# Scores of both query tiles and values of both parts issued together in the wide attention stages

### What does this kernel compute?

```python
# wide causal self attention (L2_attn): 16 heads of 64, B=4, N=256, D=128
# wide cross attention (L0_xattn with LoRA and image tokens, L3_xattn), context 512 x 96
q = split_heads(query @ w_q); k = split_heads(ctx @ w_k); v = split_heads(ctx @ w_v)
scores = jnp.einsum('bhqd,bhkd->bhqk', q, k) * SCALE
attn = jax.nn.softmax(scores, axis=-1)
out = merge_heads(jnp.einsum('bhqk,bhkd->bhqd', attn, v)) @ w_out + b_out
...
x = x + _L0_attn_ref(_layernorm(x, axis=-1), L0_attn_W, L0_attn_b)
x = x + _L0_xattn_ref(_layernorm(x, axis=-1), ctx_768, ...)
...
x = x + _L2_attn_ref(_layernorm(x, axis=-1), L2_attn_Q, L2_attn_K, L2_attn_V, L2_attn_O)
...
x = x + _L3_xattn_ref(_layernorm(x, axis=-1), ctx_768, ...)
x = x + _L3_ffn_ref(_layernorm(x, axis=-1), ...)
```

### What does the change do?

TensorE's program in the wide stages is reordered; the programs of the other engines are as before. In every even half step TensorE makes the scores of both query tiles of a batch (four matmuls), in odd ones none; in the causal stage the four masks follow. In a cross stage the values of both parts come together at the half step where those of the second part stood; the first part's are thereby one half step later. In the causal stage the values, which have one part, stay where they were. Fills, flips and output projections keep their half steps.

```diff
--- before.py
+++ after.py
@@ -900,29 +900,32 @@
                                 v.chunk.mm(proj[:, :], n).then_inc(in_filled.sem, 1)
 
                     def step(s, i, live):
-                        pair, g, qt = half_at(s, 0, live)
-                        if pair is not None:
-                            n, r = i + pair, 2 * g + qt
-                            if r % 4 == 0:
-
-                                wait_in(n, ("q", r // 4))
-                            if r % span == 0:
-
-                                wait_in(n, ("k", r // span))
-
-                            pe.wait_ge(exped.sem, exped.at(n, 4 * (g - 1) + 2 * qt + 2))
-                            nk, t = nk_of(qt), QT * g + qt
+                        pair, g, half = half_at(s, 0, live)
+                        if pair is not None and half == 0:
+                            n = i + pair
+                            if g % 2 == 0:
+
+                                wait_in(n, ("q", g // 2))
+                            if 2 * g % span == 0:
+
+                                wait_in(n, ("k", 2 * g // span))
                             k0 = g * (M if cross else N)
-                            for h in range(2):
-                                rows = pair_rows(h)
-                                last = nc.tensor.matmul(scores[:, 2 * qt + h, 0:nk], qM[rows, 0, t * P:(t + 1) * P], kT[rows, k0:k0 + nk],
-                                                        start=True, stop=cross)
-                                if cross:
-                                    last.then_inc(scored.sem, 1)
+                            for qt in range(QT):
+
+                                pe.wait_ge(exped.sem, exped.at(n, 4 * (g - 1) + 2 * qt + 2))
+                                nk, t = nk_of(qt), QT * g + qt
+                                for h in range(2):
+                                    rows = pair_rows(h)
+                                    last = nc.tensor.matmul(scores[:, 2 * qt + h, 0:nk], qM[rows, 0, t * P:(t + 1) * P], kT[rows, k0:k0 + nk],
+                                                            start=True, stop=cross)
+                                    if cross:
+                                        last.then_inc(scored.sem, 1)
                             if not cross:
-                                for h in range(2):
-                                    nc.tensor.matmul(scores[:, 2 * qt + h, nk - P:nk], ident16[:, :], masks16[:, CAUSAL, :],
-                                                     start=False, stop=True).then_inc(scored.sem, 1)
+                                for qt in range(QT):
+                                    nk = nk_of(qt)
+                                    for h in range(2):
+                                        nc.tensor.matmul(scores[:, 2 * qt + h, nk - P:nk], ident16[:, :], masks16[:, CAUSAL, :],
+                                                         start=False, stop=True).then_inc(scored.sem, 1)
                         for c in range(2):
                             pair = at_step(s, out_steps[c], live)
                             if pair is not None:
@@ -947,20 +950,20 @@
                                             c0 += P
                                     last.then_inc(flipped.sem, 1)
                         fill(s, i, live, True)
-                        for p, part in enumerate(parts):
-                            pair, g = part_at(s, VALUES, p, live)
-                            if pair is not None:
-                                n = i + pair
+                        pair, g = part_at(s, VALUES, NP_ - 1, live)
+                        if pair is not None:
+                            n = i + pair
+                            if 2 * g % span == 0:
+                                wait_in(n, ("v", 2 * g // span))
+
+                            pe.wait_ge(heads_moved.sem, heads_moved.at(n, g))
+
+                            pe.wait_ge(out_emptied.sem, out_emptied.at(n, g // 2))
+                            v0 = g * (KT if cross else QT)
+                            for p, part in enumerate(parts):
                                 for h in range(2):
                                     pe.wait_ge(moved[h].sem, moved[h].at(n, NP_ * g + p + 1))
-                                if p == 0:
-                                    if 2 * g % span == 0:
-                                        wait_in(n, ("v", 2 * g // span))
-
-                                    pe.wait_ge(heads_moved.sem, heads_moved.at(n, g))
-
-                                    pe.wait_ge(out_emptied.sem, out_emptied.at(n, g // 2))
-                                c0, v0 = 0, g * (KT if cross else QT)
+                                c0 = 0
                                 for j, q0 in part:
                                     w = (QT - q0) * P
                                     for h in range(2):
```

### Where does the old version spend its time?

One profiled execution on the slowest core, in us unless ns is written; L12 is line 12 of the kernel. 1 busy time (PEld: TensorE's weight loads), 2 busy tenths in 40 slices (PEclk: granted clock), 3 DMA queues, 4 the chain that ended last, 5 costly groups with the idle time before them and its releaser, 6 DMA issues. The chain is left out here.

```text
span 2822.1 us, 57927 instructions
## 1 busy us (share of the span) xinstructions
PE 2514.6 (89%) x20585; PEld 1603.7 (57%) x20585; DVE 1779.7 (63%) x4074; ACT 1535.3 (54%) x4979; POOL 1364.0 (48%) x1981
## 2 busy tenths in 40 slices
PE   6899978988989988978559999789999999999997
PEld 3555544645655655645444555356666666666665
DVE  4566665545656755555564555577887787878784
ACT  1455534722756755633224555357766776777664
POOL 0344442401536633320003444388877887788772
PEclk8899997998998999999768999899999999999998
DMA  3000000010000010000010000101010101101000
GB/s 71 1 1 1 1 9 1 2 34 15 2 5 1 2 34 1 1 7 1 8 29 1 1 1 1 55 17 39 20 47 20 35 24 32 35 24 47 20 26 7
DMA packets 45711, 47.85 MB, mean 17 GB/s; under 512 B 11947, under 2 KB 31413, under 8 KB 45430
## 3 DMA queue, kind: packets, MB, share of 16 engines
q1 hardware_dynamic: 45430, 44.18, 5.7%
HBM read 31.05 MB, written 0.52 MB: 11 GB/s over the span
## 5 line engine op out<-in xcount | busy, mean ns | idle before, releaser
L1033 DVE TENSOR_REDUCE negmax<-scores 128x1 f32<-128x508 f32 (+4 forms) x512 | 212.5, 467 | 213.8 <-PE scores L918 182.6
L1013 POOL TENSOR_TENSOR l_xattn_probs<-l_xattn_probs,rowinv 128x512 f32<-128x512 f32 x128 | 130.4, 1040 | 421.1 <-DVE rowinv L1025 421.1
L2273 ACT ACTIVATE net_probs<-bank,net_negmax 128x96 f32<-128x96 f32 x768 | 251.7, 341 | 105.1 <-DVE net_negmax L2409 104.0
L1013 POOL TENSOR_TENSOR lora_probs<-lora_probs,rowinv 128x508 f32<-128x508 f32 (+1 forms) x256 | 149.6, 618 | 247.3 <-DVE rowinv L1025 247.3
L2327 POOL TENSOR_TENSOR net_rope<-net_rope,net_sin_parts 128x512 f32<-128x512 f32 x192 | 244.7, 1274 | 10.5 <-DVE net_sin_parts L2379 10.5
L2335 POOL TENSOR_TENSOR net_probs<-net_probs,net_inverse 128x384 f32<-128x384 f32 x192 | 159.0, 828 | 140.1 <-DVE net_inverse L2405 140.1
L2348 POOL TENSOR_TENSOR net_rope<-net_rope,net_head_inv 128x512 f32<-128x512 f32 x192 | 201.5, 1050 | 7.5 <-POOL net_head_inv L1880 0.9
L124 DVE COPY turned<-flip 128x512 f32<-128x512 f32 (+3 forms) x280 | 163.1, 583 | 66.4 <-PE flip L945 52.3
L739 DVE TENSOR_REDUCE negmax<-scores 128x2 f32<-128x256 f32 (+2 forms) x192 | 157.7, 822 | 71.4 <-PE scores L647 42.0
L918 PE MATMUL scores<-kT,qM 64*128 64x512 f32 (+2 forms) x768 | 191.2, 575 | 6.1 <-ACT kT L122 2.5
L986 ACT ACTIVATE lora_probs<-scores,negmax 128x508 f32<-128x508 f32 (+1 forms) x256 | 117.8, 472 | 139.9 <-DVE negmax L1033 139.0
(11 more groups left out here) (435 smaller groups left out, 6508.4 us busy)
## 6 DMA issues: line engine op xcount, KB each, us to landing
net_w_qkv<-in_L_ffn_Wqkv SPq DMA_DIRECT2D x12, 768.0 KB, 6.0
net_vals_between<-net_vals SPq DMA_DIRECT2D x48, 192.0 KB, 2.5
net_w_out<-in_L_ffn_Wo SPq DMA_DIRECT2D x6, 512.0 KB, 4.2
net_vals_between<-net_vals SPq DMA_DIRECT2D x48, 64.0 KB, 2.0
moe_w<-in_L_ffn_w13T SPq DMA_DIRECT2D x8, 256.0 KB, 2.8
net_w<-in_L_ffn_W SPq DMA_DIRECT2D x6, 341.0 KB
moe_w<-in_L_ffn_w2T SPq DMA_DIRECT2D x8, 128.0 KB, 2.3
ctx_tok<-in_ctx SPq DMA_DIRECT2D x1, 768.0 KB, 6.6
```

Of the source, the lines that this page charges most:

```text
L1013: last = nc.gpsimd.tensor_tensor(own, own, rowinv[:, u * tail + w:u * tail + w + 1].to_broadcast([P, k1 - k0]), ALU.mult)
L1033: last = nc.vector.tensor_reduce(negmax[:, u * tail + w:u * tail + w + 1], scores[:, 2 * qt + h, k0:k1], AX.X, ALU.max, negate=True)
L2273: last = nc.scalar.activation(prob_blocks(g)[:, w, :], score_blocks(g)[:, w // 2, w % 2, :], ACT.Exp, bias=maxima[:, g % 4, w:w + 1], accu ...
```

### What were the times without the change?

| | |
|---|---|
| time, median of 3 | 2811.66 us (2810.72 to 2820.9) |
| profiled execution, its own time | 2823.85 us |
| its span | 2822.1 us |
| TensorE (PE) busy | 2514.6 us, 89% |
| VectorE (DVE) busy | 1779.7 us, 63% |
| ScalarE (ACT) busy | 1535.3 us, 54% |
| GpSimd (POOL) busy | 1364.0 us, 48% |
| first cross stage, 180 to 385 us: PE busy | 197.88 of 205 us |
| wide causal stage, 1050 to 1215 us: PE busy | 153.75 of 165 us |
| second cross stage, 1510 to 1785 us: PE busy | 268.82 of 275 us |

### What was expected?

TensorE was taken to set the pace in the wide stages. 41 (V copy) - 23 (joins) - 15 (qM copy) - 12 (causal) = -9 us, near 2803 us; a saved tile switch made it 2800 us, range 2778 to 2828.

### What happened to the run time?

Change in run time: +0.9%.

The changed kernel takes 2840.99 us (median of 4), the one before in the same comparison 2816.28 us: a ratio of 1.009, 95% interval 1.0064 to 1.0115. It is 25 us, 0.9%, slower.

A forecast was written before the change was run, and what follows sets the result against it.

The forecast's parts named there:

- new waits for the V copy: Cross stages: the kT fill must wait for VectorE's V copy, 0.85 us each, 48 times, adding 41 us.
- the gain of the joined groups: Cross stages: 4 fewer scores and values groups each per head pair, 64 x (0.20 + 0.16) = 23 us saved.
- the waits for the qM copy that it gave back: Cross stages: TensorE's waits for ScalarE's qM copy, 10.0 and about 7.8 us, shrink by 15 us.
- the causal stage: Wide causal stage: loses 32 scores changes (6 us) and some waits for turned and exp, about 12 us saved.
- That TensorE sets the pace and every wait of it counts in full: Wide cross and causal stages: TensorE's groups follow without a gap, so group lengths and new waits count in full.
- the way to a slower kernel that the prediction named: Merged groups keep their fixed cost, V copy waits stay: 41 - 15 - 5, about 2833 us; slower by over 0.5%: 0.19.
- The 3 us taken off for a switch back to full tiles: Wide stages: a switch back to full tiles is saved too, lowering the forecast from near 2803 to 2800 us.
- the turned copies: Cross stages: ScalarE's and VectorE's turned copies of the first part wait a values group longer, no stall expected.

### Why was the prediction wrong?

The kernel became 0.9% slower, 2841 against 2816 us. The main cause is that TensorE, which sets the pace of these stages, got new waits that its moved groups used to cover, above all for VectorE's V copy. Before, other groups stood between the V fill and the kT fill; now the kT fill comes at once and must wait until the V fill has been copied out of the one PSUM bank that both use. That happens 48 times in the two cross stages and costs 0.87 us each time, 42 us, where the joined groups save 24 us.

The proof is that with either half of the change alone one group is left between the V fill and the kT fill, and the kernel is faster than before (with the cross scores joined alone 2783.09 us, ratio 0.9885; with the cross values joined alone 2806.15 us, ratio 0.9966), while both halves in the cross stages together are slower (2827.04 us, ratio 1.0041). The time of a head pair in steady work, which the clock does not blur, shows by how much. The scores alone save 1.67 and 1.76 us per pair in the two stages, the values alone 0.60 us in both; together they cost 1.04 and 0.95 us. So 3.3 us per pair come from the combination. Three waits for the V copy make 2.6 us of it, and one new wait of the kT fill for the qM copy 0.7 us: that is all of it, within rounding.

The prediction was 2800 us, 12 us below the kernel before, as the sum of four terms: new waits for the V copy, the gain of the joined groups, the waits for the qM copy that it gave back, and the causal stage. The first two were right. The other two failed: the causal stage, 26 us off, and the waits for the qM copy, 11 us off, about the whole miss of 37 us. Point by point:

- That TensorE sets the pace and every wait of it counts in full was right. The stages lost busy time and grew by their waits: the first cross stage has 8 us less of busy TensorE, 16 us more of idle TensorE, and is 8.0 us longer.
- The wait for the V copy, forecast as 48 x 0.85 = 41 us, was right in place, number and size. The profile notes 48 waits with 37.6 us of idle time; with the V fills of two batches put ahead of the flips two waits per pair went and the pair became 1.74 us shorter, so that each wait costs 0.87 us and all of them 42 us.
- The gain of the joins, forecast as 64 x (0.20 + 0.16) = 23 us, was right: 0.21 and 0.16 us by the timeline, 24 us. That the merged groups keep their fixed cost, the way to a slower kernel that the prediction named, did not happen. The 3 us taken off for a switch back to full tiles had no row behind them, and the joins gave nothing beyond the 24 us.
- The wait for the qM copy was forecast to give back 15 us. The old waits, those of the V fill, did shrink, from 12.3 to 4.7 us in one stage and from 6.9 to 0.7 us in the other, 14 us in all. (For the second stage the prediction took 7.8 us from a row of the weight load; the matmuls themselves waited 6.9 us in the whole stage.) But the same copy is also needed by the kT fill of half step 7, which had a scores group ahead of it; without it TensorE waits 0.69 us there in every pair, 5.5 us per stage against 0.7 us before, and the net gain was about 4 us. This step looked at the pair of fills that had been waiting and not at every pair whose cover was moved.
- The causal stage was forecast 12 us shorter and became 14.2 us longer (155.2 to 169.4 us). This is the largest miss. The step counted the joins, 32 of them, and gave as much again for waits for turned and for the exponentials that would go. There was hardly any such wait to lose: in the kernel before TensorE was idle for 4.6 us in the whole stage. And it asked for no new wait. Two things were missed. First, the output projections stand in odd half steps there; the scores group and its masks that stood between the values and the projection, 0.76 us from 1128.85 to 1129.61 us, hid ScalarE's copy to outT, and without it TensorE waits 0.48 us for each of 16 projections. Second, the second query tile's scores need the exponentials of the batch before, which ScalarE ends only just then, so that in every second batch the joined group breaks apart: the first half starts at 1141.72 us and the second at 1142.47 us, 0.75 us against 0.42 us for such a group before, which takes away the gain of the join as well (TensorE waits for the exponentials for 6.5 us, 17 times). The rows, first from the timeline of all engines before, where the scores and the mask hide the copy to outT:

```profile
1128.05 0.87 PE L968 MATMUL heads<-turned,V 128*64 128x256 f32 x8
...
1128.85 0.70 PE L918 MATMUL scores<-kT,qM 64*128 64x256 f32 x4
1129.08 0.39 ACT L122 ACTIVATE outT<-heads 128x256 f32<-128x256 f32 x1
...
1129.48 0.29 PE L924 MATMUL scores<-masks,ident 128*128 128x128 bf16 x2
...
1129.61 1.11 PE L471 MATMUL heads<-l_attn_w_o,outT 128*128 128x128 f32 x8
```

and from the timeline of TensorE after:

```profile
1141.72 0.49 PE L919 MATMUL scores<-kT,qM 64*128 64x128 f32 x4
1142.47 0.70 PE L919 MATMUL scores<-kT,qM 64*128 64x256 f32 x4 [0.26 <-ACT l_attn_probs L989]
1143.11 0.40 PE L927 MATMUL scores<-masks,ident 128*128 128x128 bf16 x4
1143.34 1.08 PE L462 MATMUL proj<-xnT,l_attn_w_q 128*128 128x512 f32 x2
1144.35 0.87 PE L971 MATMUL heads<-turned,V 128*64 128x256 f32 x8
1145.70 1.16 PE L471 MATMUL heads<-l_attn_w_o,outT 128*128 128x128 f32 x8 [0.48 <-ACT outT L122]
```

With the causal scores put back into their old order the stage took 155.6 us and the kernel was 14 us above the one before instead of 25; with the output projection one half step later it took 163.7 us. By its pair time, 20.95 against 19.43 us, the stage loses 12 us in eight pairs. The remaining 2 us can be put down to the clock: in all three traces with joined causal scores it is at its lower level for 6.8 us near the start of the stage (in the changed kernel at 1079.5 us), and in none of the five others. The stage ran at a mean granted clock of 0.98, and at 1.00 before; by an estimate from these two numbers that costs 3.4 us. Why the clock falls there is open.

With the measured terms the sum reads +42 (V copy) + 10 (kT fill waiting for qM) - 24 (joins) - 14 (old qM waits) + 14 (causal) = +28 us. The three stages are 28 us longer in the profile, and the kernel is 25 us slower by the medians.

Could it have been the turned copies instead, which wait a values group longer in the cross stages? With the cross values joined alone VectorE waits 39.0 us for them in the first cross stage, TensorE only 0.7 us ahead of its flips, and the kernel is faster than before. So it was not that; that they would cause no stall was forecast rightly.

What the granted clock does to a stage length has to be kept apart. The first cross stage shrank by 18 us when the V fills were put ahead of the flips and by 18 us against the kernel before when the cross scores alone were joined; by pair times, over eight pairs, these are 14 and 13 us. The rest is mostly the clock: its mean over the stage was 0.97 before and after, and 0.98 and 0.99 in these two runs, where one hundredth is about 3 us.

The Trainium skill bears on this in "Perfetto Trace Analysis", section "Optimization Strategy": the same gap coming back all through a stretch, on the engine that should be saturated, can mean too little SBUF or PSUM for the next tile. The trace agrees: the 0.78 us gap comes 24 times in each cross stage, each time at the one bank through which all fills go. The same page, section "Matmuls", advises that independent matmul groups rotate through different PSUM banks, so that a copy out of one overlaps the next group. In the kernel before scores and values, which write elsewhere in PSUM, stood between two fills of this one and did that; they were moved away, and with the flips moved into the gap 15 of 24 waits are gone. No run gave the fills a second bank.

### What carries over to other kernels?

Before a group is moved away from its place on the engine that sets the pace, list what it stood between: each pair of neighbours that become adjacent, with the copy that the second needs from the first. Here three pairs that became adjacent left TensorE idle for 0.78 us (V fill to kT fill), 0.69 us (qM fill to kT fill) and 0.48 us (values to output projection) each time, against 0.16 to 0.21 us that a join gives. Look for waits to lose only where the profile shows some: a stage whose pace-setting engine is idle for 4.6 us cannot give back more than that in waits. Two reorderings can each be a gain and their sum a loss, if either one alone still leaves one group as cover: try them apart. In a pipeline that repeats, compare the time of one repetition: here it was steady to 0.02 us in the kernels before and after, where stage lengths moved by several us with the clock.

### What did the runs show of the hardware?

The fixed part of a group came back in full on a join: a group of 64-row matmuls took 0.20 us beside its columns (0.63 us for 256 columns, 1.06 us for 512), one of 64-column matmuls 0.16 us by the same price of a column, and a join saved 0.21 and 0.16 us. That this part belongs to the change of tile shape between groups is likely but not shown, since no run kept the shape and split the group.

A wait of TensorE costs a little more than the idle time that the profile notes for it: 0.87 us for 0.78 us noted.

Unexpected was how much the beginning of one and the same stage differs in granted clock. In the first 21 to 23 us of the first cross stage its mean was 0.69 in the kernel before, 0.74 in the changed one, 0.65 in the kernel before with the V fills ahead of the flips, and 0.86 with the cross scores joined alone, where full speed is 2.4 GHz and the lower level 1.2 GHz. From 100 us on it was 0.98 to 1.00 in all four. A stretch of 3.4 us at the lower level made a head pair 1.6 to 1.7 us longer.
